# Two graph layers by gathered tiles: gathered tiles share a PSUM product, and four smaller changes

### What does this kernel compute?

```python
def _rgcn_layer(x, W, self_w, b, src, dst, edge_type, num_nodes):
    xW = jnp.einsum('ni,rio->rno', x, W)          # 8 matrices of 256 x 256
    msg = xW[edge_type, src]
    agg = jax.ops.segment_sum(msg, dst, num_segments=num_nodes)
    return agg + x @ self_w + b

h = jax.nn.relu(_rgcn_layer(x, W1, self_w1, b1, src, dst, edge_type, 2500))
out = _rgcn_layer(h, W2, self_w2, b2, src, dst, edge_type, 2500)
result = _layernorm(x + out)
```

### What was edited?

- The gathered tiles of the mixed stage are put in groups of 3 (24 groups), 2 (70) and 1 (23), after the windows of the count matrices. The tiles of a group get the smallest offset of the group, their matmuls accumulate in one PSUM product at the group's last slot, and one addition takes the product to `sums`.
- A window's count matrix lies in one run of 960 columns of its quad (before: interleaved with the other three), and each window is stored by a DMA of its own. The matmul with the node table reads 4 x 48 columns out of the four runs.
- The zeros of the first half of `sums[:, 1]` are written by ScalarE, GpSimd and VectorE, not by four DMA copies of a cleared block.
- The bias stands in a row of its own under the residual rows (in the first layer under rows of zeros), and the identity gets a row of ones under it, so that one matmul adds both; before, the bias had a matmul of its own.
- The tables for the count matrices are computed after the second slot and lie in another place, and the slots of the builds begin at 4, not 3.

The diff, cut to its core:

```diff
-    STARTS = [sum(SIZES[:w]) for w in range(len(SIZES))]
+
+    GROUPS = SIZES + [3] * 24 + [2] * 70 + [1] * 23
+    STARTS = [sum(GROUPS[:w]) for w in range(len(GROUPS))]
...
+    closes = [{sum(GROUPS[QUAD * q:g + 1]) - 1: g - QUAD * q for g in range(QUAD * q, len(GROUPS))} for q in QUADS]
+    opened = [[sum(GROUPS[QUAD * q:QUAD * q + n]) for n in range(len(GROUPS) - QUAD * q + 1)] for q in QUADS]
+    closed = [[max((z for z in o if z <= i + 1)) for i in range(a)] for o, a in zip(opened, MIXED)]
...
-    FIRST = 3
+    FIRST = 4
+    TABLES_AT = 2
...
-        result = sb("result", [NODES, D], F32)
+        result_all = sb("result", [NODES + 1, D], F32)
+        result = result_all[0:NODES, :]
+        biased = sb("biased", [NODES + 1, D], F32)
...
+        ident_ones = ident[0:NODES + 1, 0:NODES]
+        bias = [biased[NODES:NODES + 1, :], result_all[NODES:NODES + 1, :]]
+        with_bias = [biased[:, :], result_all[:, :]]
...
-        quads = [sums[:, 1, OVL + i * QS:OVL + (i + 1) * QS].rearrange("p (k g c) -> p k g c", k=KT, g=QUAD)
+        AT_TABLE = AT_SPOT + SPOTS * P
+        hot_spot = sums[:, 0, AT_TABLE:AT_TABLE + MOST]
...
-        quad_dram = nc.dram_tensor("quad_dram", (QUADS[0], P, QS), F32).ap()
+        quad_dram = nc.dram_tensor("quad_dram", (QUADS[0], QUAD, P, STEPS), F32).ap()
...
-        CLEAR_BLOCK = 2000
-        COPIES = OVL // CLEAR_BLOCK - 1
-        CLEAR_ACT = 3400
-        CLEAR_POOL = 7400
+        CLEAR_ACT, CLEAR_POOL, CLEAR_DVE = [0, 1900], [3400, 7600], [7400, 0]
+        CLEAR_CUT = 5800
...
-            sp.wait_ge(s_block, 1)
-            for i in range(1, COPIES + 1):
-                at = i * CLEAR_BLOCK
-                sp.dma_start(sums[:, 1, at:at + CLEAR_BLOCK], sums[:, 1, 0:CLEAR_BLOCK]).then_inc(cleared_dma, 16)
             for layer, (w, sw, b, table) in enumerate(((w1, self_w1, b1, x), (w2, self_w2, b2, hidden))):
...
-                    sp.dma_start(quads[p % 2].rearrange("p k g c -> p (k g c)"),
-                                 quad_dram[ORDER[1][p], :, :]).then_inc(quad_in[p % 2], 16)
+                    sp.dma_start(quads[p % 2].rearrange("p g k c -> p g (k c)"),
+                                 quad_dram[ORDER[1][p], :, :, :].rearrange("g p s -> p g s")).then_inc(quad_in[p % 2], 16)
...
-                sp.dma_start(bias[:, :], b.rearrange("(a o) -> a o", a=1)).then_inc(weights_in, 16)
+                sp.wait_ge(s_biased, 1)
+                sp.dma_start(bias[layer], b.rearrange("(a o) -> a o", a=1)).then_inc(weights_in, 16)
                 if layer == 0:
-                    for p in range(QUADS[0]):
-                        sp.wait_ge(evacuated, QUAD * CHUNKS * (p + 1))
-                        sp.dma_start(quad_dram[ORDER[0][p], :, :],
-                                     quads[p % 2].rearrange("p k g c -> p (k g c)")).then_inc(quad_out[p % 2], 16)
+                    sp.wait_ge(s_widest_t, 1)
+                    sp.dma_start(ident_ones[NODES:NODES + 1, :], ones[:, 0:NODES]).then_inc(weights_in, 16)
+                    for n in range(QUAD * QUADS[0]):
+                        p, g = n // QUAD, n % QUAD
+                        sp.wait_ge(evacuated, CHUNKS * (n + 1))
+                        sp.dma_start(quad_dram[ORDER[0][p], g, :, :],
+                                     quads[p % 2][:, g, :, :].rearrange("p k c -> p (k c)")).then_inc(quad_out[p % 2], 16)
...
-            pool.memset(sums[:, 0, CLEAR_ACT:CLEAR_POOL], 0.0).then_inc(cleared_pool, 1)
+            pool.memset(sums[:, 0, CLEAR_POOL[0]:CLEAR_DVE[0]], 0.0).then_inc(cleared_pool, 1)
+            pool.memset(biased[:, :], 0.0).then_inc(s_biased, 1)
+            pool.memset(sums[:, 1, CLEAR_POOL[1]:OVL], 0.0).then_inc(cleared_pool, 1)
...
-                mm = pe.matmul(ps_out[:, :], ones[:, 0:NODES], bias[:, :], start=False, stop=stop and layer == 0)
                 if layer:
                     pe.wait_ge(residual_in, 16 * n + 16)
-                    mm = pe.matmul(ps_out[:, :], ident[0:NODES, 0:NODES], result[:, :], start=False, stop=stop)
-                return mm
+                return pe.matmul(ps_out[:, :], ident_ones, with_bias[layer], start=False, stop=stop)
 
...
+            def multiply_group(layer, g):
+                first, stop = opened[layer][g], opened[layer][g + 1]
+                to = product(0, g)
+                pe.wait_ge(hot, HOTS[layer] + stop)
+                for i in range(first, stop):
+                    pe.wait_ge(landed[i % RING], 16 * (layer * RINGS[0] + i // RING + 1))
+                pe.wait_ge(added, A0 + BASE[layer] + opened[layer][max(g - 1, 0)])
+                for h in range(HALVES):
+                    for i in range(first, stop):
+                        mm = pe.matmul(to[:, h, :], rows[:, i % RING, h * P:(h + 1) * P], onehot[:, i % RING, :],
+                                       start=i == first, stop=i == stop - 1)
+                mm.then_inc(multiplied, stop - first)
+
...
-                mm = pe.matmul(ps_dense[:, h, :, :], dense_x[0:K, k, h * P:(h + 1) * P], quads[p % 2][0:K, k, :, :],
+                mm = pe.matmul(ps_dense[:, h, :, :], dense_x[0:K, k, h * P:(h + 1) * P], quads[p % 2][0:K, :, k, :],
...
-                    multiply(i % RING, product(0, i), HOTS[layer] + i + 1,
-                             16 * (layer * RINGS[0] + i // RING + 1), A0 + BASE[layer] + i - 1)
-                    if layer == 0 and i == 4:
+                    if i in closes[layer]:
+                        multiply_group(layer, closes[layer][i])
...
+            def clear_first(h, a, z):
+                act.activation(sums[:, h, a:z], zero[:, 0:1].broadcast_to((P, z - a)), ACT.Copy).then_inc(cleared, 1)
+
+            clear_first(0, CLEAR_ACT[0], CLEAR_POOL[0])
...
+            clear_first(1, CLEAR_ACT[1], CLEAR_CUT)
...
+            clear_first(1, CLEAR_CUT, CLEAR_POOL[1])
...
-            dve.memset(sums[:, 1, 0:CLEAR_BLOCK], 0.0).then_inc(s_block, 1)
-            dve.memset(sums[:, 0, CLEAR_POOL:OVL], 0.0).then_inc(cleared_dve, 1)
+            dve.memset(sums[:, 1, 0:CLEAR_ACT[1]], 0.0).then_inc(cleared_dve, 1)
+            dve.memset(sums[:, 0, CLEAR_DVE[0]:OVL], 0.0).then_inc(cleared_dve, 1)
...
-                while a < len(SIZES):
+                while a < len(GROUPS):
                     z = a
-                    while z < len(SIZES) and SIZES[z] == SIZES[a]:
+                    while z < len(GROUPS) and GROUPS[z] == GROUPS[a]:
                         z += 1
-                    yield a, z, offset_all[:, STARTS[a]:STARTS[a] + (z - a) * SIZES[a]].rearrange("p (w n) -> p w n", w=z - a)
+                    yield a, z, offset_all[:, STARTS[a]:STARTS[a] + (z - a) * GROUPS[a]].rearrange("p (w n) -> p w n", w=z - a)
...
+                dve.tensor_copy(late_spot[:, :], hot_spot[:, HOT[0]:MOST]).then_inc(s_hot, 1)
+                dve.tensor_copy(late_step[:, :], hot_step[:, HOT[0]:MOST]).then_inc(s_hot, 1)
+                dve.wait_ge(s_hot, 10)
...
-                    dve.wait_ge(cleared, 1)
-                    dve.wait_ge(cleared_pool, 1)
-                    dve.wait_ge(cleared_dve, 1)
-                    dve.wait_ge(cleared_dma, 16 * COPIES)
-                    dve.wait_ge(s_block, 1)
+                    dve.wait_ge(cleared, 3)
+                    dve.wait_ge(cleared_pool, 2)
+                    dve.wait_ge(cleared_dve, 2)
                 else:
-                    dve.wait_ge(cleared, 1 + KEPT)
+                    dve.wait_ge(cleared, 3 + KEPT)
...
-                dve.scalar_tensor_tensor(out=quads[p % 2][:, i * KC:(i + 1) * KC, g, :],
+                dve.scalar_tensor_tensor(out=quads[p % 2][:, g, i * KC:(i + 1) * KC, :],
...
+            def load_group_offsets(layer, g):
+                half, w = g // LOAD % 2, QUAD * QUADS[layer] + g
+                dve.reg_load(offs[half * LOAD:(half + 1) * LOAD], single[0:1, TILES + 7 + w:TILES + 7 + w + LOAD].bitcast(I32))
...
-                load_offsets(0, HOT[layer])
+                load_group_offsets(layer, 0)
...
+                    if layer == 0 and i == TABLES_AT:
+                        hot_tables()
...
-                    dve.wait_ge(multiplied, M0 + T0 + i + 1)
-                    dve.wait_ge(added, A0 + T0 + i)
-                    if hot_adds:
-                        dve.wait_ge(hot_added, hot_adds)
-                    add(product(0, i), dve.snap(offs[i % (2 * LOAD)], min_val=0, max_val=LIM)).then_inc(added, 1)
-                    if i % LOAD == 0:
-                        load_offsets(i + LOAD, HOT[layer] + i + LOAD)
+                    if i in closes[layer]:
+                        g = closes[layer][i]
+                        dve.wait_ge(multiplied, M0 + T0 + i + 1)
+                        dve.wait_ge(added, A0 + T0 + opened[layer][g])
+                        if hot_adds:
+                            dve.wait_ge(hot_added, hot_adds)
+                        add(product(0, g), dve.snap(offs[g % (2 * LOAD)], min_val=0, max_val=LIM)).then_inc(
```

(105 more changed lines are left out.)

21 lines of the change are left out of this document (9 added, 12 removed).

### What does the profiler show before the change?

One profiled execution on the slowest core, in us unless ns is written; L12 is line 12 of the kernel. 1 busy time (PEld: TensorE's weight loads), 2 busy tenths in 40 slices (PEclk: granted clock), 3 DMA queues, 4 the chain that ended last, 5 costly groups with the idle time before them and its releaser, 6 DMA issues. The chain is left out here.

```text
span 1304.7 us, 26059 instructions
## 1 busy us (share of the span) xinstructions
PE 1189.5 (91%) x7302; PEld 1078.8 (83%) x7303; DVE 562.6 (43%) x1581; ACT 471.4 (36%) x541; POOL 890.2 (68%) x950
## 2 busy tenths in 40 slices
PE   2898998889989999998986999998998999999898
PEld 2787888888878888887875998998998888888786
DVE  6665555555433333334325334444344333333432
ACT  3996654443444454322126100000014343442314
POOL 5776666666666667777737777777677677666775
PEclk9998999888979999999998989999897999999999
DMA  8734444444433444433428545655533343333344
GB/s 273 239 106 149 154 154 146 146 150 144 151 106 108 116 118 120 120 116 114 118 61 255 167 160 164 216 165 191 191 108 106 109 120 114 115 116 112 113 121 130
DMA packets 71081, 185.29 MB, mean 142 GB/s; under 512 B 16109, under 2 KB 38219, under 8 KB 68706
## 3 DMA queue, kind: packets, MB, share of 16 engines
q0 software_dynamic: 44400, 121.30, 31.8%
q1 hardware_dynamic: 26610, 63.09, 14.0%
HBM read 157.42 MB, written 22.81 MB: 138 GB/s over the span
## 5 line engine op out<-in xcount | busy, mean ns | idle before, releaser
L576 PEld LDWEIGHTS bank<-onehot,rows 128*128 128x128 f32 x3700 | 534.4, 202 | 124.9 <-issue 87.1
L576 PE MATMUL bank<-onehot,rows 128*128 128x96 f32 x3700 | 547.6, 285 | 90.2 <-DVE sums L996 63.4
L996 DVE TENSOR_TENSOR sums<-sums,bank 128x192 f32 x925 | 326.0, 352 | 622.1 <-PE bank L576 537.0
L427 POOL DMA_INDIRECT rows<-in_x_dram,src_now x470 | 444.8, 946 | 213.1 <-PE bank L576 106.9
L427 POOL DMA_INDIRECT rows<-hidden,src_now x455 | 430.1, 945 | 171.8 <-issue 105.3
L607 PE MATMUL bank<-sums 128*128 128x192 f32 (+1 forms) x1600 | 342.9, 342 | 0.0
L563 PE MATMUL bank<-weights,packed 128*125 128x256 f32 x1216 | 303.4, 388 | 0.7 <-ACT packed L709 0.6
L607 PEld LDWEIGHTS bank<-sums 128*128 128x128 f32 (+1 forms) x1600 | 277.4, 200 | 17.6 <-issue 2.2
L563 PEld LDWEIGHTS bank<-weights,packed 128*125 128x125 f32 x1216 | 216.7, 191 | 26.6 <-ACT packed L709 1.4
L709 ACT ACTIVATE packed<-sums 128x1000 f32 (+1 forms) x76 | 153.5, 2022 | 214.6 <-DVE sums L996 140.0
L773 ACT ACTIVATE sums<-sums,hot_step 128x961 bf16<-128x961 int16 x170 | 173.0, 1098 | 12.9 <-DVE hot_step L962 7.9
(11 more groups left out here) (89 smaller groups left out, 290.0 us busy)
## 6 DMA issues: line engine op xcount, KB each, us to landing
quad_dram<-sums SPq DMA_DIRECT2D x9, 1920.0 KB, 7.2
sums<-quad_dram SPq DMA_DIRECT2D x9, 1920.0 KB, 8.3
rows<-in_x_dram,src_now POOLq DMA_INDIRECT x470
rows<-hidden,src_now POOLq DMA_INDIRECT x455
weights<-in_L_gnn_W_dram SPq DMA_DIRECT2D x16, 256.0 KB
sums<-sums SPq DMA_DIRECT2D x4, 1000.0 KB, 12.9
own<-in_x_dram SPq DMA_DIRECT2D x20, 125.0 KB
hidden<-result SPq DMA_DIRECT2D x20, 125.0 KB
```

The lines of the kernel that those rows point to most:

```text
L427: return pool.indirect_dma_start(out=rows[:, buf, :], out_offset=None, in_=table, in_offset=bass.IndirectOffsetOnAxis(ap=index, axis=0))
L576: mm = pe.matmul(to[:, h, :], rows[:, buf, h * P:(h + 1) * P], onehot[:, buf, :], start=True, stop=True)
L996: return dve.tensor_tensor(part, part, to, ALU.add)
```

### How fast was the old version?

| | |
|---|---|
| time, median of 3 (lowest, highest) | 1302.43 us (1299.61, 1304.47) |
| the profiled execution: time, span | 1306.48 us, 1304.7 us |
| mean granted TensorE clock | 0.947 |
| busy: TensorE matmul, weight loads | 1189.5 us (91%), 1078.8 us (83%) |
| busy: GpSimd, VectorE, ScalarE | 890.2 us (68%), 562.6 us (43%), 471.4 us (36%) |
| DMA | 185.29 MB, mean 142 GB/s |

### What was expected?

TensorE, with gaps, was taken to bound the first layer's grouped stage, GpSimd's gathers the second layer's. Terms 22 + 3 + 5 + 4 + 10 = 44 us, taken as 40 for overlaps, from 1302.4 gave 1262 us, between 1238 and 1288.

### Did it help?

Faster: a run takes 4.4% less time than it did.

The changed kernel takes 1245.47 us (median of 4, 1239.95 to 1246.48) against 1301.02 us before (1298.84 to 1304.47): a ratio of 0.956, 95% interval 0.953 to 0.960, or 56 us less. The profiled execution took 1246.48 us, with a span of 1244.6 us (before: 1304.7 us) and a mean granted clock of 0.956.

A forecast was written before the change was run, and what follows sets the result against it.

The forecast's parts named there:

- The wait on additions in the first layer's mixed stage: First layer's grouped stage: of 28.2 us that TensorE waits for VectorE's additions, groups remove most, 22 us.
- 3 us for the clock: First layer's grouped stage: a better granted clock brings 3 us more.
- The second layer, 5 us: Second layer's gathered tiles: GpSimd needs 1.25 us per gather against 1.28 us seen, so only 5 us can come back.
- The start, 4 us: Kernel start: the first addition's 5.77 us wait for zero copies goes; with longer preparation on VectorE, 4 us counted.
- The bias, 10 us, all in the second layer: Residual matmul takes the bias along: second layer drops 20 matmuls at 0.50 us, 10 us; first layer gains nothing.
- The way to the other side: Both layers: late-freed buffers hold GpSimd up 0.3 us in 94 larger groups, 56 us lost, about 1318 us; slower 0.06.
- Count matrices stored in smaller pieces: Storing the count matrices: smaller pieces move the same bytes off the path; no term in the sum.

### Why was the prediction right, and where its steps were off?

The main cause of the 56 us is that the gathered tiles go in groups that share a PSUM product: with single tiles again the changed kernel took 1273.8 us, 28 us more. The bias row under the residual is worth 19 us (1264.4 us with the bias in a matmul of its own), the zeros written by the engines 4 us (1249.7 us with the DMA copies). Undone one at a time, these three make 51 us; some 4 us are not assigned, less than the half width of one interval (0.0037 of 1301 us). The forecast of 1262 us, 1238 to 1288 us, had the direction right and held the time, but the gain was sized at 40 us, 16 us short. That it came as near is in part luck: the first layer's groups were priced too high (25 us; undone, they cost 20 us), the bias and the second layer's groups too low.

- **The wait on additions in the first layer's mixed stage (gathered tiles beside the count matrices), sized at 22 us, and 3 us for the clock.** Right in cause, and near in the sum, but not in its two parts. The wait on additions went from 28.2 to 1.7 us and the stage, from its first to its last matmul with the node table, is 21.8 us shorter. Of this only 12 us are idle time of TensorE, as a new wait of 15.3 us came, for the 0/1 marks of the next build of a count matrix; the other 10 us are nearly the same matmuls done in less time, at a granted clock of 0.97 in place of 0.94. With the groups alone undone the stage went back by 15.9 us. The reason given, that additions are halved and have two or three slots, was right in both halves: with pairs that have two products and two additions, 18 us of the gain were there, and sharing the product brought some 17 us more; groups of up to three lost some 7 us of that. Not foreseen was where the waits were: 27 of the 28.2 us stood at the nine ends of a quad, where VectorE adds four windows in 1.43 us ahead of a tile. The new wait stands behind that same addition on the same engine; with groups of at most two it was 10.6 us and the time 1238.8 us.
- **The second layer, 5 us, because GpSimd needs 1.25 us for a gather.** The bound was real: in the changed kernel the list has 41 gathers in each 50 us between 765 and 915 us, where it had 38 or 39 before, and TensorE now waits for gathers. The term was too small. It took the stage's pace, 1.28 us a gather, from one stretch of 60 us; over the whole stage the trace of before has 232 gathers in the 303 us from 683 us, 1.31 us each, and that of the changed kernel 240 in the 301 us from 649 us, 1.25 us each. The difference, 0.052 us, makes some 12 us for 235 tiles. Without groups the layer's mixed stage was 12.3 us longer, of which the part behind it gave back 4.9 us, so that the layer was 7.4 us longer.
- **The start, 4 us.** Right: with the DMA copies of zeros put back the kernel took 4.2 us more, and in the changed kernel the first matmul with the node table comes 4.7 us earlier than before.
- **The bias, 10 us, all in the second layer.** This is the step that failed. It priced the matmul that the second layer drops by its 256 columns from a neighbour with 125 rows (0.50 us), and said that the first layer gains nothing, as it keeps as many matmuls. But the one dropped had a single row, and cost more than its columns, and in the first layer too a matmul of one row gave way to one of 126 rows. With a one-row matmul for the bias again, the first layer's loop took 8.0 us more with no matmul more, against 0.38 us for each of 20 node tiles in the traces, 7.6 us; the part with the second layer's loop, where there is a matmul more, took 12.5 us more, and the whole kernel 19 us. The trace of before had the sign of it: 0.33 us ahead of the one-row weight load, ended by nothing that the profile shows, 40 times (13.3 us in all).
- **The way to the other side**, buffers that come free late and hold GpSimd up by 0.3 us a group, 56 us in all, did not come: GpSimd issued faster, not slower. Groups of 3 did cost some 7 us against pairs; 4.7 us of the difference stand in the builds' waits for their marks (15.3 against 10.6 us), and the reason stays open.
- **Count matrices stored in smaller pieces**, put off the path: no stage got longer. The matmuls that read them in four runs take 331 ns a record on average, against 342 ns before, but that is not the new layout: with the same layout and single tiles it is 341 ns, and the median is 326 ns in all three. This was read from the traces alone; no run undid the layout.

The Trainium skill, TensorEngine Tiling (Array Packing), "Key Properties", says that "Changing tiling mode (not just tile) drains the TensorE". The two stops of 0.33 us, ahead of and behind the matmul with one row on partition 32, could be such a drain; that the mode changes there is not in the trace, and no run shows it.

### What carries over to other kernels?

Look where a wait lies before pricing it: 28 us spread over 250 tiles and 3 us at each of nine places ask for different cures, and here pairs with room for both products in a bank brought 18 us, about as much as then halving the additions (17 us). Once the wait is gone, look at what stands next in the same engine's queue. The matmul of one row was not priced by its columns here; with a row of ones under an operand that was multiplied anyway, the matmul of 126 rows took 380 ns a record, as the one of 128 rows and the same 256 columns beside it.

### What did the runs show of the hardware?

- A matmul with one row (on partition 32) among others of 125 to 128 rows cost 0.38 us more in the stream than one of 126 rows with the same 256 columns: the weight loads ahead of it and behind it each waited 0.33 us.
- A stop of TensorE of 1.85 us was followed by matmuls at half speed, 1.14 us in place of 0.58 us for a tile, up to some 255 us, 6 us later: the granted clock of that stretch was 0.64. Another stop of 1.32 us fell within it. In the changed kernel the first three quad ends, with stops of 2.7 to 3.0 us, had a granted clock of 0.66 to 0.83, and the next five, with stops of 1.34 us at most, kept 1.00.
